# A graph kernel's last edge pass: normalising after the pass instead of inside it

**Trace summary.** One profiled execution on the slowest core, in us unless ns is written; L12 is line 12 of the kernel. 1 busy time (PEld: TensorE's weight loads), 2 busy tenths in 40 slices (PEclk: granted clock), 3 DMA queues, 4 the chain that ended last, 5 costly groups with the idle time before them and its releaser, 6 DMA issues. The chain is left out here.

```text
span 6287.2 us, 125542 instructions
## 1 busy us (share of the span) xinstructions
PE 3833.4 (61%) x27584; PEld 3362.6 (53%) x27585; DVE 3831.1 (61%) x9631; ACT 1858.1 (30%) x4344; POOL 4553.3 (72%) x5211
## 2 busy tenths in 40 slices
PE   2555555555555466667589969936665664666665
PEld 1444444444444355555488868835565553444444
DVE  6333333555565677777777777765555556666666
ACT  1000000122211333333355555521111124444444
POOL 6777776777777577777578858847777767777773
PEclk9666676666766688888799989967777777788777
DMA  3222222222222455555488767822222221222221
GB/s 120 68 69 69 69 69 65 65 69 68 69 69 69 124 173 171 170 172 170 133 247 249 227 198 251 251 74 68 69 69 69 69 63 54 69 69 69 69 70 42
DMA packets 446424, 691.25 MB, mean 110 GB/s; under 512 B 89517, under 2 KB 204474, under 8 KB 446218
## 3 DMA queue, kind: packets, MB, share of 16 engines
q0 software_dynamic: 127936, 263.97, 16.2%
q10 hardware_dynamic: 210816, 255.92, 12.5%
q1 hardware_dynamic: 107594, 170.62, 8.6%
HBM read 504.02 MB, written 186.12 MB: 110 GB/s over the span
## 5 line engine op out<-in xcount | busy, mean ns | idle before, releaser
L654 POOL DMA_INDIRECT u_parts<-table,src x3136 | 2977.2, 949 | 1102.1 <-issue 950.7
L1217 DVE SCALAR_TENSOR_TENSOR onehot<-dst,minus_row,beside 128x512 f32<-128x512 f32 x1220 | 906.1, 743 | 426.5 <-issue 311.7
L728 PE MATMUL ps_u<-u_parts,onehot 128*128 x2928 | 599.9, 373 | 735.6 <-SPq L499 654.0
L728 PE MATMUL ps_sum<-u_parts,onehot 128*128 x2928 | 595.9, 368 | 658.1 <-SPq L499 332.2
L728 PEld LDWEIGHTS ps_sum<-msg,onehot 128*128 128x128 f32 x5856 | 840.3, 216 | 230.6 <-issue 153.7
L728 PEld LDWEIGHTS ps_u<-u_parts,onehot 128*128 128x128 f32 x2928 | 527.1, 272 | 796.8 <-issue 796.7
L728 PE MATMUL ps_sum<-msg,onehot 128*128 128x128 f32 x5856 | 915.0, 306 | 62.6 <-DVE msg L385 44.6
L654 POOL DMA_INDIRECT ring<-table,src x784 | 746.5, 952 | 276.1 <-issue 238.3
L728 PEld LDWEIGHTS ps_sum<-u_parts,onehot 128*128 128x128 f32 x2928 | 524.9, 269 | 729.4 <-issue 729.0
L831 ACT ACTIVATE wide_t<-ps_a 128x512 f32<-128x512 f32 x244 | 144.6, 593 | 1988.8 <-PE ps_a L687 1932.6
L1473 DVE TENSOR_TENSOR zu<-ps_u,ring 128x512 f32<-128x512 f32 x732 | 503.3, 688 | 367.3 <-PE ps_u L770 206.9
(11 more groups left out here) (187 smaller groups left out, 6353.8 us busy)
## 6 DMA issues: line engine op xcount, KB each, us to landing
ring<-z_rows SPq DMA_DIRECT2D x392, 256.0 KB, 3.6
hots<-hot_rows ACTq DMA_DIRECT2D x248, 256.0 KB, 3.5
hot_rows<-hots ACTq DMA_DIRECT2D x244, 256.0 KB
u_parts<-table,src POOLq DMA_INDIRECT x3136
z_rows<-ring SPq DMA_DIRECT2D x196, 256.0 KB
table<-hots ACTq DMA_DIRECT2D x122, 256.0 KB
wide<-hot_rows ACTq DMA_DIRECT2D x120, 256.0 KB, 3.4
wide_t<-hot_rows ACTq DMA_DIRECT2D x120, 256.0 KB, 3.4
```

Of the source, the lines that this page charges most:

```text
L654: nc.gpsimd.indirect_dma_start(out=slot(p, c % slots)[:, t * P:(t + 1) * P], out_offset=None, in_=tables[p], in_offset=bass.IndirectOffset ...
L728: last = nc.tensor.matmul(sums[k % len(sums)][:, 0:P], lhsT=onehot[:, k % HOTS, t, :], rhs=rows(t), start=(t == 0), stop=(t == TILES - 1))
L1217: V.scalar_tensor_tensor(out=onehot[:, k % HOTS, :, :], in0=per_row(dst[:, ds(chunk * TILES, TILES)], [P, TILES, P]), scalar=minus_row0[:, ...
```

**Timings so far.**

| what | value |
|---|---|
| time before, median (lowest to highest) | 6288.22 us (6285.18 to 6289.6) |
| the profiled execution: its time, its span | 6288.96 us, 6287.2 us |
| busy share of the span: PE, DVE, ACT, POOL | 61%, 61%, 30%, 72% |
| mean granted TensorE clock | 0.781 of full speed |
| first and last gather of the edge pass start at | 5198 us, 6201.9 us |
| highest traffic in a fortieth of the span | 251 GB/s |
| 256 KB load of a chunk, issue to landing (median) | 3.6 us |

**Task.**

```python
def _L3_gnn_ref(H, edge_index, edge_attr, W1, b1, W2, b2, gamma, beta):
    src, dst = (edge_index[0], edge_index[1])
    Hj = H[src]
    feat = jnp.concatenate([Hj, edge_attr], axis=-1)
    h = jax.nn.gelu(feat @ W1 + b1, approximate=False)
    m = h @ W2 + b2
    agg = jax.ops.segment_sum(m, dst, num_segments=H.shape[0])
    x = H + agg
    mu = jnp.mean(x, axis=-1, keepdims=True)
    var = jnp.mean((x - mu) ** 2, axis=-1, keepdims=True)
    return (x - mu) * jax.lax.rsqrt(var + EPS) * gamma + beta
```

**Change tried.** In the edge pass a window now ends when `x + agg` and its block moments (`bn_stats`) are there: the rows are stored to an internal tensor `y_rows`, and the moments stay in `stats`, a column per block. When the pass is over and all rows are stored, SyncE loads them back into `x` in four pieces; the LayerNorm factors of all blocks are made at once; ScalarE normalises nine groups of four blocks and VectorE the other four, VectorE multiplies by gamma, GpSimd adds `h`, and SyncE stores four pieces of the output.

Two more things change. In all five gathered passes the last chunk has only its two tiles with edges gathered, where before it had four, and what SyncE waits for is counted accordingly. The updates of `x` and `h` ahead of the edge steps read the bias and beta from PSUM copies, and gamma too is read from PSUM.

```diff
{DIFF}
```

More of the change, by code:

```diff
@@ L40 @@
 assert GROUP == UNROLL and BLOCKS - 1 + GROUP <= NB
-assert STEPS <= 256 and CHUNKS <= 2 * P
+LAST_TILES = math.ceil(N_EDGES / P) - (CHUNKS - 1) * TILES
+assert 0 < LAST_TILES <= TILES and STEPS <= 256 and CHUNKS <= 2 * P
 CONV1, CONV2, CAPS1, CAPS2, CAPS3, MEAN, EDGE = range(7)
@@ L51, in uses_before, with tiles_before @@
     return sum(CHUNKS // SLOTS[g] for g in kind if g < p and j < SLOTS[g])
+def tiles_before(p, j):
+    ends = sum((CHUNKS - 1) % SLOTS[g] == j for g in GATHERS if g < p)
+    return uses_before(p, j, GATHERS) * TILES - ends * (TILES - LAST_TILES)
 def build(nc, x_in, src_in, dst_in, dst_rows_in, row_last_in, last_row_in, last_col_in, attr_rows, w1, b1, w2, b2, w_mean, b_mean,
@@ L168, in build @@
         caps_p = ps_c[:, 0:GROUP * CAPS]
-        edge_h = ps_c[:, :].rearrange("p (t f) -> p t f", f=P)
+        ga_p = beside[:, 0:P]
         plain_sums = (ps_sum[0], ps_sum[1], ps_u[0], ps_u[1])
@@ L183, in build @@
         hot_rows = nc.dram_tensor("hot_rows", [STEPS, P, 2 * TILES * P], bf16, kind="Internal").ap()
+        y_rows = nc.dram_tensor("y_rows", [P, NB * P], fp32, kind="Internal").ap()\
+            .rearrange("p (b f) -> p b f", f=P)
         z_rows = nc.dram_tensor("z_rows", [CHUNKS, P, TILES * P], fp32, kind="Internal").ap()
@@ L258, in build @@
         h_in = [sem(f"h_in{q}") for q in range(PIECES)]
+        y_in = [sem(f"y_in{i}") for i in range(4)]
+        out_scaled = sem("out_scaled")
+        out_ready = sem("out_ready")
+        stored = sem("stored")
         root_in = sem("root_in")
@@ L434, in build @@
         CUTS = [(g, min(g + 4, GROUPS)) for g in range(0, GROUPS, 4)]
+        assert len(CUTS) == len(y_in)
+        VECTOR_NORMS = (3, 7, 11, 12)
+        SCALAR_NORMS = [g for g in range(GROUPS) if g not in VECTOR_NORMS]
         NORMED = [0, GROUPS, GROUPS + NORM_GROUPS, 2 * GROUPS + NORM_GROUPS]
@@ L492, in _, with publish @@
                 there_sems = rows_loaded if loads else rows_in
[L493 to L498, removed]
+                def publish(j, q, last=False, p=p, there_sems=there_sems, loads=loads):
+                    if loads:
+                        sp.wait_ge(there_sems[j], (q + 1 + uses_before(p, j, (CAPS2, CAPS3))) * 16)
+                    else:
+                        tiles = tiles_before(p, j) + TILES
+                        if last and j == (CHUNKS - 1) % SLOTS[p]:
+                            tiles -= TILES - LAST_TILES
+                        sp.wait_ge(there_sems[j], q * (16 * TILES) + 16 * tiles)
                     sp.sem_inc(landed, 1)
@@ L525, in far_round @@
                         for j in range(RING):
-                            publish(half * RING + j, q)
+                            publish(half * RING + j, q, last)
                             if frees:
@@ L530, in far_round, with round_of @@
                             load_attr(1 - half, q * 2 + (1 + half))
-                def round_of(q, first, p=p, loads=loads):
+                def round_of(q, first, last=False, p=p, loads=loads):
                     c0 = q * RING
@@ L548, in round_of @@
                         else:
-                            publish(j, q)
+                            publish(j, q, last)
                             if p == CAPS1:
@@ L558, in _ @@
                 one_round(0, True)
-                with sp.Fori(1, rounds - 1 if p == EDGE else rounds) as q:
+                with sp.Fori(1, rounds if loads else rounds - 1) as q:
                     one_round(q, False)
-                if p == EDGE:
-                    far_round(rounds - 1, False, True)
+                if not loads:
+                    one_round(rounds - 1, False, True)
                 keys = keys_of(CHUNKS - RING, RING)
@@ L570, in _ @@
             sp.wait_ge(rows_stored, 16 * WINDOWS * 4)
+            for i, (g0, g1) in enumerate(CUTS):
+                b0, b1 = g0 * GROUP, min(g1 * GROUP, BLOCKS)
+                sp.dma_start(x[:, b0:b1, :], y_rows[:, b0:b1, :]).then_inc(y_in[i], 16)
+            for g0, g1 in CUTS:
+                sp.wait_ge(out_ready, g1)
+                sp.dma_start(out.rearrange("p (b f) -> p b f", f=P)[:, g0 * GROUP:g1 * GROUP, :],
+                             acc[:, g0 * GROUP:g1 * GROUP, :]).then_inc(stored, 16)
+            sp.wait_ge(stored, 16 * len(CUTS))
         @block.gpsimd
@@ L652, in _ @@
                         pool.wait_ge(slot_free, before_this + c + 1 - slots)
-                    for t in range(TILES):
+                    for t in range(TILES if c < CHUNKS - 1 else LAST_TILES):
                         nc.gpsimd.indirect_dma_start(
@@ L660, in _ @@
                         messages(m)
+            for g in range(GROUPS):
+                pool.wait_ge(out_scaled, g + 1)
+                at = slice(g * GROUP, (g + 1) * GROUP)
+                nc.gpsimd.tensor_tensor(acc[:, at, :], acc[:, at, :], h[:, at, :], ALU.add).then_inc(out_ready, 1)
         @block.tensor
@@ L1071, in body @@
                 if on(k, 12) and have(12):
[L1072 to L1079, removed]
+                    store_window(s, y_rows[:, blocks_at(act, s, 12, chunk), :], win_y, win_out,
+                                 s.back(12) + (3 * STEPS + UNROLL))
+            over_steps(act, ENGINE.Activation, body, 12)
+            norm_rows(x, acc, groups=0)
+            for g in SCALAR_NORMS:
+                act.wait_ge(y_in[g // 4], 16)
+                norm_group(x, acc, ACT.Identity, g)
         @block.vector
@@ L1545, in _ @@
             dve.wait_ge(blocks_normed, NORMED[3])
+            bo_p, bt_p = ps_c[:, 0:P], ps_c[:, P:2 * P]
+            V.tensor_copy(bo_p, BO[:, :])
+            link(V.tensor_copy(bt_p, BT[:, :]))
             for b in range(NB):
-                last = V.scalar_tensor_tensor(out=x[:, b, :], in0=BO[:, :], scalar=deg[:, b:b + 1],
+                last = V.scalar_tensor_tensor(out=x[:, b, :], in0=bo_p, scalar=deg[:, b:b + 1],
                                               in1=x[:, b, :], op0=ALU.mult, op1=ALU.add)
             link(last)
-            link(V.tensor_tensor(h[:, :, :], h[:, :, :], BT[:, :].unsqueeze(1).to_broadcast([P, NB, P]),
+            link(V.tensor_tensor(h[:, :, :], h[:, :, :], bt_p.unsqueeze(1).to_broadcast([P, NB, P]),
                                  ALU.add))
@@ L1577, in edge_body @@
                     win = blocks_at(dve, s, 11, chunk)
-                    dve.wait_ge(win_normed, s.back(11) + STEPS * 2)
+                    dve.wait_ge(rows_stored, s.back(11).in_rounds(16, 16 * WINDOWS * 3))
                     V.tensor_tensor(win_y, x[:, win, :], product_of(s, 3, 11), ALU.add)\
                      .then_inc(win_out, UNROLL)
-                    window_moments(s, 3, 2, 11, win_y)
-                if on(k, 13) and have(13):
-                    window_scales(s, 2, 13, slice(0, GROUP))
@@ L1584, in edge_body @@
[L1584 to L1592, removed]
@@ L1593, in _ @@
-            over_steps(dve, ENGINE.DVE, edge_body, 15)
-            dve.wait_ge(step_added, STEPS * (EDGE + 1))
+                    dve.wait_ge(win_out, s.back(11) + (STEPS * 3 + UNROLL))
+                    V.memset(small[:, 7, 0:1], 0.0)
+                    for t in range(GROUP):
+                        last = V.bn_stats(stats[:, win, :][:, t, :], win_y[:, t, :])
+                    last.then_inc(win_counted, UNROLL)
+                    dve.wait_ge(win_counted, s.back(11) + (STEPS * 2 + UNROLL))
@@ new lines, in _ @@
+            over_steps(dve, ENGINE.DVE, edge_body, 11)
+            dve.wait_ge(step_added, STEPS * (EDGE + 1))
+            V.tensor_copy(ga_p, GA[:, :])
+            layernorm(None, acc)
+            dve.wait_ge(moments_ready, norms[0])
+            for g in range(GROUPS):
+                if g in VECTOR_NORMS:
+                    dve.wait_ge(y_in[g // 4], 16)
+                    for t in range(GROUP):
+                        b = g * GROUP + t
+                        last = V.tensor_scalar(acc[:, b, :], x[:, b, :], small[:, 3, b:b + 1],
+                                               small[:, 4, b:b + 1], ALU.mult, ALU.add)
+                    link(last)
+                else:
+                    dve.wait_ge(blocks_normed, NORMED[3] + SCALAR_NORMS.index(g) + 1)
+                at = slice(g * GROUP, (g + 1) * GROUP)
+                V.tensor_tensor(acc[:, at, :], acc[:, at, :],
+                                ga_p.unsqueeze(1).to_broadcast([P, GROUP, P]), ALU.mult).then_inc(out_scaled, 1)
```

**Effect.** New time over old: 0.9889, so faster.

The changed kernel takes 6217.34 us, median of four executions (6216.72 to 6219.43); before it was 6288.21 us (6285.18 to 6289.6). The ratio is 0.9889, 95% interval 0.9876 to 0.9901: 71 us less. The profiled execution took 6216.72 us, its span is 6214.8 us, 72.4 us shorter than before.

A forecast was written before the change was run, and what follows sets the result against it. The prediction took the edge pass as bound by nearly unbroken gathers and a slower step chain. With steps under 16 us, the last gather near 6164 us plus 20 us drain and 33 us LayerNorm gave 6219 us, range 6196 to 6248 us.

The forecast's parts named there:

- The steps fall behind the gathers: Edge pass: steps at 17.08 us a window against about 16.0 us of gathers, so the span ends about 84 us after the last gather.
- Some 4 us a window saved: Edge-pass windows: moment operations, square-root wait, four normalisations and table loads taken out save some 4 us, bringing steps under 16 us.
- The last gather ends near 6164 us: End of the edge pass's gathers: from 6203 us, less 17, 10 and 12 us, to near 6164 us.
- 17 us of stall: Two gathers beside the long VectorE updates of x and h: from 12.29 and 6.82 us to near 0.95 us each.
- 10 us of ring waits: GpSimd in the edge pass: its ring waits go, 10 us back.
- 12 us of empty tiles: Five gathered passes: two empty tiles in each no longer gathered, 2.5 us each, 12 us back.
- 20 us of drain: End of the edge pass: 20 us from last gather to landed rows, where the pass before needed 33.0 us.
- 33 us of final LayerNorm: New work after the edge pass: read-back, 16 us of ScalarE blocks, scaling, adding and last store, overlapped by quarter, 33 us.
- If the windows stay near 17 us: Edge-pass rival: queue and issue time hold windows; 12 to 29 us back against 33 us, about 6302 us; slower given 0.04.

**Why the prediction was right, and where it was not.**

The main cause of the 71 us: the old window work on VectorE is gone from the edge pass's step loop. With that share alone put back into the changed kernel (small moment operations, gamma, the addition of `h`) it took 6295.38 us, 78 us more; with ScalarE's share alone 6217.46 us, no more than without. A window, the work that follows every fourth step, came every 16.96 us before, where its gathers need 16.0 us; without the old work the steps need 12.98 us when rows never lack. So the steps, which had been slower than the gathers, now wait for them, and the gathers' other savings reach the end as well.

Step by step:

- "The steps fall behind the gathers, and the end comes 84 us after the last gather": shown. In the kernel before, freeing the two stalled gathers alone (bias and beta from PSUM) gave back 17 us of GpSimd time, and all of it went into waiting for slots of the ring, 11.9 us before and 29.0 us then; the time stayed (6288.07 for 6288.72 us, within the noise of 5.7 us).
- "Some 4 us a window saved, so the steps fall under 16 us": right in size. With half of the pass's tiles gathered, so that rows never lack, a window takes 12.98 us on average, where it took 16.96 us before. The prediction drew those 4 us from the wait for the square root, ScalarE's normalisations and table loads, and VectorE's small operations alike. That part was wrong: the shares of the two engines do not add. With VectorE's share put back alone (2.75 us of work) a window went from 13.19 to 17.05 us in a stretch without waits for gathered rows, so that share alone makes up nearly all of the difference. ScalarE's share (in the kernel before, over 49 windows, 78.2 us of normalisations, 127.1 us of table loads and 10.1 us of roots, so 4.4 us a window) took it to 15.41 us in the same stretch, which is longer than without, but still shorter than the gathers' 16.0 us, and so the time did not show it. Both together, with VectorE's wait for the root, gave 16.86 us over the pass, where VectorE's share alone gave 16.78 us, and 8 us of time; why ScalarE's share adds so little beside VectorE's was not traced.
- How VectorE's share lengthens a window (not foreseen): VectorE's sequence was about 2.9 us longer by its own operations, and 0.8 us more went into waiting for TensorE: behind 5.1 us of idle time instead of 2.7 us its next pair of matmuls took 2.07 instead of 1.32 us, at a granted clock of 0.50 instead of 0.62 in the stretch from there.
- "The last gather ends near 6164 us (17 us of stall, 10 us of ring waits, 12 us of empty tiles)": it ends at 6163.82 us. The first gather of the edge pass starts 10.8 us earlier, the gathers from first to last take 28.2 us less: 17.2 us of stall, 8.3 us of ring waits beyond the ordinary pause, and 2.5 us of two tiles. The size of the stall was also measured by itself: with the PSUM copies undone in the changed kernel it took 6235.14 us, 17.8 us more. The first 10.8 us were split over the passes as 2.3, 2.2, 4.5 (the three capsule passes together, of which only one gathers) and 1.9 us. That all of it is the tiles was not tested by a run, and two tiles explain 2.5 us of the 4.5. Of the five other profiled runs with these tiles left out, four start the edge pass at 5187.1 to 5188.7 us, but one at 5196.2 us, against 5198.7 us before; so luck between executions has a part in how well 6164 us was met.
- "20 us of drain and 33 us of final LayerNorm": 14.9 and 36.1 us, 51.0 us in all. The two errors nearly cancelled. The drain was judged by a pass with a longer window pipeline. The LayerNorm's end was sized by ScalarE's 16 us, and ScalarE took 14.0 us; but from 6193 us on the chain runs through VectorE, where four normalisations took 3.5 us beside a run of GpSimd's additions and 2.1 us beside a single one (below).
- "If the windows stay near 17 us, about 6302 us": with all of the window work put back and everything else of the change kept, the kernel took 6303.37 us. The number of that case was right, but not its reason: with the window work gone the steps need 12.98 us, so it was this work, and not queue and issue time, that held the windows near 17 us.

Two gathers stood still beside VectorE operations with two inputs in SBUF (12.29 and 6.82 us each), and the gathers ran on beside the same operations with one input in PSUM (0.94 us each). The Trainium skill, GPSIMD Engine Reference, section 8 (Key points), says that GpSimd shares its SBUF interfaces with VectorE and contends with VectorE instructions that have two SBUF inputs; these lengths agree.

What stays open: whether the kernel before got some of the 9.0 us back for which its first steps had waited for rows, when those rows came 17 us earlier. The median moved by 0.6 us, the profiled execution by 5.1 us, and the noise of 5.7 us covers both.

**What to carry to other kernels.**

When two engines go round one ring, find out which one sets the pace before pricing a saving: the same 17 us stall was worth 0.6 us while the steps were slower than the gathers, and 17.8 us once they were faster. A producer that is gathering or issuing for 99% of the time can still be the one that is ahead; its lead and its few waits for slots show it. Work moved out of a loop does not pay by its sum over engines: here VectorE's share alone was worth 78 us, and ScalarE's share beside it 8 us more. And a share that is put back into a loop that waits for another engine shows nothing in the time until it uses up that wait: ScalarE's lengthened a window by 2.2 us and the kernel by 0.1 us. Look at the wait, and not only at the time, before calling such work free.

**What the runs showed of the hardware.**

A run of 52 VectorE instructions, back to back and 13.74 us in all, held one gather for 12.29 us: the gather did not get in between the short instructions, and ended at 5231.03 us, 0.8 us after the run (5230.22 us) in the kernel before. Only the gather ahead of it, which began 0.92 us into the run (5217.40 us), still took no more than 1.03 us. With one operand in PSUM the same instructions took 13.53 us in all and held no gather.

The contention also goes the other way. Timeline of the changed kernel's end (start, length): VectorE's normalisation of a group of four blocks reads one SBUF tensor, GpSimd's addition two.

```profile
6189.15 2.06 DVE L1634 TENSOR_SCALAR acc<-x,small 128x128 f32<-128x128 f32 x4
6189.31 1.30 POOL L695 TENSOR_TENSOR acc<-acc,h 128x512 f32<-128x512 f32 x1 [0.27 <-DVE acc L1640]
...
6192.00 4.94 POOL L695 TENSOR_TENSOR acc<-acc,h 128x512 f32<-128x512 f32 x4 [1.40 <-DVE acc L1640]
...
6193.76 3.52 DVE L1634 TENSOR_SCALAR acc<-x,small 128x128 f32<-128x128 f32 x4
```

Four blocks took 2.06 us beside a single addition of 1.30 us, and 3.52 us beside the unbroken run of additions from 6192.00 to 6196.94 us. The same two lengths come again at 6203.99 us (2.06 us, beside one addition) and 6199.71 us (3.64 us, beside a run); GpSimd's additions took 1.25 to 1.30 us each in either case. The Trainium skill, SBUF — State Buffer, section "SBUF: two separate sides", says that of a GpSimd operation and a VectorE operation in one of its two-port modes (or with two SBUF inputs, against a GpSimd operation that reads SBUF), whichever starts first gets the shared pair of ports for its whole instruction. The lengthening would fit that, but no run here shows in which mode these normalisations, with their single SBUF input, ran.
